# A transformer decoder kernel: negated row maxima kept in spare rows of q, a different order of TensorE work, and a last stage that sums by diagonal products

**Profile.** The page is one execution under the profiler, slowest core; times in us unless marked ns, Lnnn a source line. Parts: engine busy times, 40 slices in busy tenths (PEclk is TensorE's granted clock), DMA queues, the critical chain, the costliest instruction groups (busy, mean ns, idle before and its releaser), DMA issues. The chain is left out here.

```text
span 862.2 us, 18721 instructions
## 1 busy us (share of the span) xinstructions
PE 734.9 (85%) x7143; PEld 455.0 (53%) x7143; DVE 472.2 (55%) x1240; ACT 301.5 (35%) x702; POOL 212.8 (25%) x254
## 2 busy tenths in 40 slices
PE   3899987887799999998999998699699999999900
PEld 2687765665554455665666666377344444444400
DVE  4446655956548887565554555269433333333347
ACT  0123233334420102344334443233265555555400
POOL 7000011113300000000000000145456666665500
PEclk8779998989959999999999999589799999999955
DMA  9400000000097000000000000095122222222272
GB/s 252 138 2 2 2 3 1 3 2 4 2 307 244 0 1 1 2 2 2 2 2 2 2 2 2 22 244 187 37 74 87 87 87 86 87 86 81 71 255 95
DMA packets 47421, 55.32 MB, mean 64 GB/s; under 512 B 6790, under 2 KB 42470, under 8 KB 46630
## 3 DMA queue, kind: packets, MB, share of 16 engines
q1 hardware_dynamic: 37126, 33.72, 13.4%
q0 software_dynamic: 6656, 16.85, 6.2%
q10 hardware_dynamic: 3552, 3.54, 1.4%
HBM read 41.45 MB, written 12.65 MB: 63 GB/s over the span
## 5 line engine op out<-in xcount | busy, mean ns | idle before, releaser
L671 ACT ACTIVATE pt<-bank 128x512 f32<-128x512 f32 x192 | 104.3, 595 | 249.7 <-PE bank L406 249.7
L819 DVE TENSOR_REDUCE nmf<-bank 128x4 f32<-128x512 f32 x192 | 123.5, 685 | 106.0 <-PE bank L378 104.8
L378 PE MATMUL bank<-kk,qT 32*128 32x256 f32 x768 | 114.8, 417 | 12.8 <-ACT pt L671 6.5
L1097 POOL TENSOR_TENSOR rstd<-vare,half 128x1 f32<-128x1 f32 x32 | 18.2, 570 | 387.8 <-DVE vare L882 387.8
L378 PEld LDWEIGHTS bank<-kk,qT 32*128 32x128 f32 x768 | 69.8, 192 | 40.0 <-issue 24.3
L1587 PE MATMUL bank<-wgu,g_xgT 128*64 x256 | 90.8, 478 | 0.0
L1587 PE MATMUL bank<-g_wgu,g_xgT 128*64 128x352 f32 x256 | 90.8, 478 | 0.0
L406 PE MATMUL bank<-nm,sel 32*128 32x128 f32 x768 | 87.8, 348 | 0.0
L390 PE MATMUL bank<-qT,kk 32*128 32x512 f32 x256 | 78.2, 689 | 1.7 <-ACT pt L671 1.2
L1552 POOL DMA_INDIRECT out_rows<-g_og,g_out_row x64 | 63.4, 991 | 58.2 <-DVE g_og L1656 55.1
L406 PEld LDWEIGHTS bank<-nm,sel 32*128 32x128 f32 x768 | 59.6, 198 | 19.5 <-issue 19.5
(11 more groups left out here) (243 smaller groups left out, 1354.6 us busy)
## 6 DMA issues: line engine op xcount, KB each, us to landing
wgu<-in_L_ffn_w_gate SPq DMA_DIRECT2D x4, 1408.0 KB
wgu<-in_L_ffn_w_up SPq DMA_DIRECT2D x4, 1408.0 KB
wd<-in_L_ffn_w_down SPq DMA_DIRECT2D x32, 176.0 KB
g_y<-out_rows SPq DMA_DIRECT2D x4, 768.0 KB, 16.7
g_y<-out_rows ACTq DMA_DIRECT2D x4, 768.0 KB, 17.4
sparse_table<-f_m_re SPq DMA_DIRECT2D x2, 1024.0 KB, 13.0
f_m_re<-sparse_table SPq DMA_DIRECT2D x2, 1024.0 KB, 5.9
f_idx_row<-in_L_ffn_mask_idx SPq DMA_DIRECT2D x1, 1024.0 KB
```

The source lines that it names most:

```text
L378: return pe.matmul(bank, q, k, start=first, stop=r == 1, skip_group_check=True)
L671: act.activation(T.pt[2 * (t % 2) + u][:, :], STB[u][:, :], ACT.Exp, scale=own[v].scale).then_inc(exp_done, 1)
L819: dve.tensor_reduce(T.nmf[v % 2][:, 2 * (c % 2) + u, at:at + 4], SB[u][:, :].rearrange("p (h k) -> p h k", h=4), AX.X, ALU.max, negate=Tru ...
```

**Starting point.**

| | before |
|---|---|
| median of 3 runs | 863.38 us |
| the profiled execution's own time | 863.99 us |
| span of its trace | 862.2 us |
| PE busy | 734.9 us (85%) |
| DVE busy | 472.2 us (55%) |
| ACT busy | 301.5 us (35%) |
| L406 `subtract_max`, 768 matmuls | 87.8 us busy |
| granted TensorE clock, mean | 0.921 |
| granted clock from 837 to 857 us | 0.50 |
| expert rows of the last stage, 6.3 MB | arrive between about 827 and 843 us, near 350 GB/s |

**Computes.**

```
scores = einsum(q, k) * scale                     # causal mask in two of the four attentions
probs  = softmax(scores)                          # exp(scores - row maximum) / sum
out    = einsum(probs, v)
# attention 1 and 4 ("wide"): 16 heads of 16; attention 2 and 3 ("narrow"): 32 query heads of 8, 8 key heads
...
y = x + sum over 6 chosen experts of weight_k * expert_k(x)      # last mixture of experts
result = (y - mean(y)) / sqrt(var(y) + 1e-5)
```

**Modification.** In the narrow units the selection matmuls go. DVE writes the negated maxima straight into rows 16 and 17 of each strip of the staged queries `qs`, which are transposed once more (four transposes instead of one) and copied over `qT` (128x512 instead of 128x128). The keys get a second pair of copies, `kk[:, 256:512]`, with ones in row 16 or 17, so that one matmul gives the transposed scores with the maximum already subtracted. The high and low split is left out for narrow units, and `qs` has three buffers in place of two. Wide units keep `subtract_max`.

TensorE's order: in steps of four-pair hosts `transpose_pv` moves ahead of the second `fill`, `project_out` moves from the third step to the fourth, ahead of the values product, and in two-pair hosts `transpose_att` moves ahead of the values product. ACT and DVE follow (`copy_att`, `normalise`).

The last stage: the tiles 1, 2, 4, 5 and 7 are summed on TensorE, as a product with the identity and six products with diagonal matrices of the weights, made by ACT; 0, 3 and 6 stay on DVE. Each load is cut in two halves, all are issued by SyncE (SP), and statistics, norm and store go tile by tile.

```diff
@@ scores_t, narrow case
-                    pe.matmul(STB[u][:, :], T.kk[v % 3][rows, kind * 128:(kind + 1) * 128], T.qT[v % 3][rows, :],
-                              start=not own[v].causal, stop=False, skip_group_check=True)
+                    return pe.matmul(STB[u][:, :], T.kk[v % 3][rows, 256 + kind * 128:256 + (kind + 1) * 128], T.qT[v % 3][rows, :],
+                                     start=not own[v].causal, stop=True, skip_group_check=True)
@@ fill
-                if t:
+                if t and own[t[0]].wide:
                     for slot in range(4):
                         for u in range(2):
                             last = subtract_max(*t, u, slot)
@@ transpose_maxima
-                pe.wait_ge(nm_split, m + 1)
+                if own[m].wide:
+                    pe.wait_ge(nm_split, nth(m, wide))
+                else:
+                    pe.wait_ge(max_done, 2 * before[m + 1])
                 pe.wait_ge(k_ready, len([p for p in place if p <= place[m] + 1]))
-                pe.transpose(PB[:, 0:128], T.nm[:, :].bitcast(F32), T.ident[:]).then_inc(nmt_done, 1)
+                if own[m].wide:
+                    pe.transpose(PB[:, 0:128], T.nm[:, :].bitcast(F32), T.ident[:]).then_inc(nmt_done, 1)
+                    return
+                for g in range(4):
+                    last = pe.transpose(PB[:, g * 128:(g + 1) * 128], T.qs[m % 3][:, g, :], T.ident[:])
+                last.then_inc(nmt_done, 1)
@@ TensorE's order
             for w, c, count in hosts:
+                if count == 4 and c == 1:
+                    transpose_pv(unit(w - 1))
                 fill(w, c)
...
                 elif count == 2:
+                    transpose_att(unit(w - 1))
                     values(previous(w, c))
                     transpose_maxima(unit(w + 1))
                     transpose_x(unit(w + 3))
-                    transpose_att(unit(w - 1))
                     project_out(unit(w - 1))
...
                 elif c == 1:
-                    transpose_pv(unit(w - 1))
                     transpose_qk(unit(w + 2))
                     project_v(unit(w + 2))
                     values(previous(w, c))
                 elif c == 2:
                     values(previous(w, c))
                     transpose_att(unit(w - 1))
+                else:
                     project_out(unit(w - 1))
-                else:
                     values(previous(w, c))
                     transpose_maxima(unit(w + 1))
                     transpose_x(unit(w + 3))
@@ copy_maxima (ACT)
+                if own[m].wide:
+                    act.activation(T.nm1[:, :], PB[:, 0:128], ACT.Copy).then_inc(nm_copied, 1)
+                else:
+                    act.activation(T.qT[m % 3][:, :], PB[:, :], ACT.Copy).then_inc(nm_copied, 1)
@@ keys (DVE), narrow case: out 128x512 instead of 128x256
+                    dve.tensor_tensor(T.kk[m % 3][:, :].rearrange("p (e k) -> p e k", e=4), PB[:, 0:128].unsqueeze(1).broadcast_to([128, 4, 128]),
+                                      T.kinds[:, 2:6].unsqueeze(2).broadcast_to([128, 4, 128]), ALU.mult).then_inc(k_ready, 1)
@@ maxima (DVE)
+                        g = 2 * (c // 2)
+                        dve.tensor_reduce(T.qs[v % 3][:, g:g + 2, 32 * j + 16:32 * j + 18], SB[u][:, :].rearrange("p (g e k) -> p g e k", g=2, e=2),
+                                          AX.X, ALU.max, negate=True).then_inc(max_done, 1)
@@ combine, the new TensorE and ACT parts
+            for i, t in enumerate(ON_PE):
+                for k in range(TOP):
+                    act.activation(G.diag[:, i, k, :], T.ident[:], ACT.Copy, scale=G.w[:, t, k:k + 1]).then_inc(diag_ready, 1)
...
+            for t in ON_PE:
+                pe.matmul(total(t), T.ident[:], T.x_all[:, t, :], start=True, stop=False, skip_group_check=True)
+            for i, t in enumerate(ON_PE):
+                for k in range(TOP):
+                    if k % half == 0:
+                        pe.wait_ge(diag_ready, i * TOP + k + half)
+                        pe.wait_ge(loaded[t][k // half], 16)
+                    last = pe.matmul(total(t), G.diag[:, i, k, :], G.y[:, t, k, :], start=False, stop=k == TOP - 1, skip_group_check=True)
+                last.then_inc(summed, 1)
```

More of the change, by code:

```diff
@@ L152, in attention @@
     narrow = lambda cfg: not cfg.wide
+    wide = lambda cfg: cfg.wide
     with_out = lambda cfg: cfg.out
@@ L363, in transpose_qk @@
                 for g in range(4):
-                    pe.transpose(PA[:, g * 128:(g + 1) * 128], T.qs[m % 2][:, g, :], T.ident[:])
-                pe.transpose(PB[:, 0:128], T.qs[m % 2][:, 4, :], T.ident[:]).then_inc(t2_done, 1)
+                    pe.transpose(PA[:, g * 128:(g + 1) * 128], T.qs[m % 3][:, g, :], T.ident[:])
+                pe.transpose(PB[:, 0:128], T.qs[m % 3][:, 4, :], T.ident[:]).then_inc(t2_done, 1)
             def scores(v, c, u, r):
@@ L404, in subtract_max @@
                 rows = slice(32 * j, 32 * j + 32)
-                which = slot if own[v].wide else 4 + 2 * slot + c // 2
-                return pe.matmul(STB[u][:, slot * 128:(slot + 1) * 128], T.sel[rows, which, :], T.nm1[rows, :],
+                return pe.matmul(STB[u][:, slot * 128:(slot + 1) * 128], T.sel[rows, slot, :], T.nm1[rows, :],
                                  start=False, stop=slot == 3, skip_group_check=True)
@@ L443, in fill @@
                             for u in range(2):
-                                scores_t(*t, u, r, e)
-                if t:
+                                last = scores_t(*t, u, r, e)
+                                if last:
+                                    last.then_inc(st_done, 1)
+                if t and own[t[0]].wide:
                     for slot in range(4):
@@ L682, in copy_maxima @@
                 act.wait_ge(nmt_done, m + 1)
-                act.activation(T.nm1[:, :], PB[:, 0:128], ACT.Copy).then_inc(nm_copied, 1)
+                if own[m].wide:
+                    act.activation(T.nm1[:, :], PB[:, 0:128], ACT.Copy).then_inc(nm_copied, 1)
+                else:
+                    act.activation(T.qT[m % 3][:, :], PB[:, :], ACT.Copy).then_inc(nm_copied, 1)
             def copy_att(m):
@@ L727, in _ @@
                 elif count == 2:
+                    copy_att(unit(w - 1))
                     copy_maxima(unit(w + 1))
                     copy_xt(unit(w + 3))
-                    copy_att(unit(w - 1))
                 elif c == 0:
@@ L766, in rope @@
                 dve.wait_ge(rope_a, (m - FFN_AT + 1) * 3)
-                dve.wait_ge(pads_cleared, 2)
-                dve.wait_ge(t2_done, nth(m - 2, narrow))
-                out = T.qs[m % 2][:, :, :].rearrange("p g (j z) -> p g j z", z=32)[:, :, :, 0:16]
+                dve.wait_ge(nmt_done, m - 2)
+                out = T.qs[m % 3][:, :, :].rearrange("p g (j z) -> p g j z", z=32)[:, :, :, 0:16]
                 dve.tensor_tensor(out, T.rope_a[:, :].rearrange("p (g j z) -> p g j z", g=5, j=4),
@@ L817, in maxima @@
                     dve.wait_ge(s_done, 2 * (before[v] + c) + u + 1)
-                    at = 4 * (c // 2)
-                    dve.tensor_reduce(T.nmf[v % 2][:, 2 * (c % 2) + u, at:at + 4], SB[u][:, :].rearrange("p (h k) -> p h k", h=4),
-                                      AX.X, ALU.max, negate=True).then_inc(max_done, 1)
+                    j = 2 * (c % 2) + u
+                    if own[v].wide:
+                        at = 4 * (c // 2)
+                        dve.tensor_reduce(T.nmf[v % 2][:, j, at:at + 4], SB[u][:, :].rearrange("p (h k) -> p h k", h=4),
+                                          AX.X, ALU.max, negate=True).then_inc(max_done, 1)
+                    else:
+                        g = 2 * (c // 2)
+                        dve.tensor_reduce(T.qs[v % 3][:, g:g + 2, 32 * j + 16:32 * j + 18], SB[u][:, :].rearrange("p (g e k) -> p g e k", g=2, e=2),
+                                          AX.X, ALU.max, negate=True).then_inc(max_done, 1)
             def split_maxima(m):
-                if not has(m):
+                if not has(m) or not own[m].wide:
                     return
@@ L830, in split_maxima @@
                 dve.tensor_copy(nm[:, :, 0:heads], T.nmf[m % 2][:, :, 0:heads]).then_inc(nm_hi, 1)
-                dve.wait_ge(nm_hi, m + 1)
+                dve.wait_ge(nm_hi, nth(m, wide))
                 dve.tensor_tensor(nm[:, :, heads:2 * heads], T.nmf[m % 2][:, :, 0:heads], nm[:, :, 0:heads].bitcast(F32), ALU.subtract).then_inc(nm_split, 1)
@@ L1031, in _ @@
             dve.tensor_tensor(T.b_k[:], T.b_kk[:].unsqueeze(1).broadcast_to([128, 2, 2]), T.kinds[:, 0:2].unsqueeze(2).broadcast_to([128, 2, 2]), ALU.mult).then_inc(b_k_ready, 1)
-            dve.tensor_copy(T.sel[:], T.rounds[:].unsqueeze(2).broadcast_to([128, 12, 128]))
+            dve.tensor_copy(T.sel[:], T.rounds[:].unsqueeze(2).broadcast_to([128, 4, 128]))
             for i, m in enumerate((T.mask_qk, T.mask_kq)):
@@ L1037, in _ @@
```

(150 more changed lines are left out.)

2 lines of the change are left out of this document (removed).

**Outcome.** Faster: a run takes 3.9% less time than it did.

The change made the kernel faster: 827.2 us (median of 10 runs, 825.23 to 835.62) against 863.39 us (median of 10, 857.41 to 871.11). The ratio is 0.9606, with a 95% interval from 0.957 to 0.9642. A ratio here compares the means of the fast runs and leaves out those in a slower state, such as two of the kernel before at 871 us, so 0.9606 stands for 34.0 us and not for the 36.2 us between the medians, and a median beside a ratio need not divide to it.

A forecast was written before the change was run, and what follows sets the result against it. The prediction took TensorE to bound the narrow attentions. Its terms, 25.6 - 5.5 + 8 + 8, gave about 36 us less, taken as 33 us after some returning waits: 830 us, with a range of 814 to 848 us.

The forecast's parts named there:

- Each of 64 narrow fills 0.40 us shorter, 25.6 us, less 5.5 us for transposes: Narrow attentions: fills without selection matmuls save 25.6 us in all; three more transposes for each of 16 units cost 5.5 us.
- The larger copy of q, counted as nothing: Narrow units: longer copy of q and maxima (596 ns against 283) is offset by the dropped split on DVE.
- These 20 us reach the end, but for a few: Whole kernel: of about 36 us summed gain, some returns as waits for maxima and exponentials, so 33 us was taken.
- The new order is worth 8 us: Narrow attentions: the new order aims at 16.4 us of waits for att and atT; 8 us counted.
- The pulled-up transpose waits for ScalarE's copy in the second attention: Second attention: the values transpose ahead of the second fill waits for the copy, with no projection to cover it.
- The shorter fills no longer cover the maxima: Narrow fills: they no longer cover maxima (1.3 us a pair on DVE) or exponentials (1.1 us on ACT).
- the strongest way to the other side: Uncovered maxima and exponentials, a microsecond's transpose wait per unit and half-clock last-stage products give back all gains: 866 us.
- The last stage gives 8 us: Last stage: with 18 sums on DVE, others on TensorE, the end follows the loads in some 10 us; 8 us counted.
- The rival, TensorE at the half clock through all 35 products: Last stage: its 35 products run at half clock, part of the case where all gains are lost, 866 us.

**Why the prediction was right, and which of its terms were not.**

Measured were 827.2 us where 830 was forecast, in the range of 814 to 848. The cause of the gain is threefold, and each part was measured alone on the kernel before: the new order of TensorE's work gave 12.3 us (ratio 0.9857), the maxima in spare rows of q 12.2 us (0.9859), the new last stage 8.0 us (0.9907). They add up to 32.5 us; all together gave 34.0 (0.9606). Each of these has an interval of some 4 us either way. So the mechanisms held, but that the total came so near was in part luck: one term was too large and another too small.

- *Each of 64 narrow fills 0.40 us shorter, 25.6 us, less 5.5 us for transposes.* The step was right in its mechanism. With the selections gone the values product starts 0.52 us after the second group of transposed scores, where it took 0.92. The busy time of the group (87.8 us for 768 matmuls, 58.5 for 512) would have promised more than double; reading the timeline's starts was the right way. The transposes cost what was forecast: from their start to the next start it is 0.50 us for four (367.48 to 367.98) against 0.17 for one (364.04 to 364.21), 0.33 us a unit where 0.35 was counted. The larger copy of q, counted as nothing, cost a little: the masks that wait for it lie 0.88 us ahead of their scores where it was 0.75. "TensorEngine Tiling (Array Packing)" of the Trainium skill says under Key Properties that different tiles can work in parallel, and this trace agrees: in the kernel before the selections start at 362.57 us while the scores of other strips run to 363.14.

```profile
362.57 0.62 PE L406 MATMUL bank<-nm,sel 32*128 32x128 f32 x2
```

- *These 20 us reach the end, but for a few.* This is the term that was mis-sized: 12.2 us reached it. In attention 3, with the clock at 1.00, the maxima in spare rows alone saved 0.73 us for each unit where 1.25 was expected. The difference is the wait for att, which grew from 3.8 to 7.1 us: DVE's chain of maxima (1.29 us a pair), reciprocal and att no longer hid behind the fill. In the traces of the kernel before and of that with this part alone the two narrow attentions differ by 2.6 and 5.1 us; where the rest of the 12.2 us comes from is not shown, as stretches with the same code differ by several microseconds between traces.
- *The new order is worth 8 us.* Too small: it gave 12.3 us alone, 8.9 of them in attention 3, where both waits (0.69 us for att and 0.56 for atT in one unit) went entirely. The term was taken from the waits of TensorE between 90 and 420 us and left out most of the wide attentions, where the transpose moved ahead of the values product saves as well: the waits for atT were 4.8 us in attention 1 and 5.2 in attention 4 before and 0.9 and 0.6 after, and the two attentions took 3.3 and 2.7 us less. The maxima in spare rows alone left the unit distances there as they were (11.05 us in attention 1, 10.85 in attention 4), the order alone shortened them to 10.60 and 10.27. With only the transpose of the values product put back, the kernel after took 841.8 us (ratio 0.9735), and its attention 3 109.3 us against 103.8.
- *The pulled-up transpose waits for ScalarE's copy in the second attention.* Right: that wait was 9.6 us in 7 waits after. It pushed out a wait for att that had been 7.6 us in 8 waits there, so it neither cost nor gave much in that attention.
- *The shorter fills no longer cover the maxima; this was named as the strongest way to the other side.* It is there, in a small measure. The two gains overlap in attention 3: alone they save 5.1 and 8.9 us, together 11.7 and not 14.0. The stretch after has no recorded wait before a matmul, but the mask matmuls ahead of the scores, which wait for the same banks, lie apart, and their weight loads have 3.7 us of waits for the maxima where it was 1.3: from the first mask to the scores it is 0.45 us where nothing holds them (358.17 to 358.62) and 0.95 where DVE does (363.83 to 364.78), and in a unit 0.95 us more than before. With that the unit adds up: four fills save 1.60 us, two waits 1.25, the transposes take 0.33 and the masks 0.95, which leaves 1.57; measured were 16.36 and 14.75 us from unit to unit, 1.61 less. Taking the maxima over half the keys in the kernel after, with all else on TensorE and ACT as it was, shortened attention 3 by 4.0 us and attention 2 by 5.6; of the 0.66 us that a unit of attention 3 gained, 0.58 lie in these distances. That shows DVE's reductions as the wait that the shorter fills uncovered. "TensorEngine Tiling (Array Packing)" of the Trainium skill warns under PSUM Bottleneck that copying out of PSUM may become the limit once tiling has made TensorE four times as fast. Here matmuls were left out instead and DVE reduces from PSUM, but the trace shows the like: TensorE waits 10.1 us for maxima in attention 2, where it had been 1.5.
- *The last stage gives 8 us.* It did: 8.0 us with the new stage alone, 9.3 between the two traces from the first load to the end. The stage was only measured as a whole, so the share of TensorE's products, of the halved loads and of the norm tile by tile stays open. The rival, TensorE at the half clock through all 35 products, did not come. The granted clock rose from 0.60 between 806 and 811 us to 1.00 from 811 to 816, while the products ran almost without a break. "TensorE: Matmul & The Clock Gate" of the Trainium skill describes under What's actually happening the low clock as the default that activity releases, and this trace agrees.

What stays open is the size of the overlap in attention 2. The clock falls to half there at other times in each trace (133 to 140, 173 to 181 and 235 to 256 us before, 134 to 138 and 226 to 247 after), so differences of a few microseconds in that stage are not to be assigned.

**What to carry to other kernels.**

Price a removed matmul by the starts in the timeline, from its predecessor's to its successor's, not by its group's busy time, when strips of the array work side by side. Then look at what the other engines do in the same step: if DVE and ACT need nearly as long as TensorE, the saved time turns into a wait, and if a mask or another small matmul stands between, that wait may be listed at its weight load and not at a matmul. Issuing a transpose early, so that the copy behind it runs beside a block of independent work, can be worth as much as removing work: here the new order gave 12.3 us and the matmuls left out 12.2. When such an order is priced, count its waits in every stage that it touches.

**What the runs showed of the hardware.**

A stretch of attention with the same code repeats to 0.1 us in the traces of two kernels when the granted clock is 1.00 (attention 3, 115.5 us twice), while the time of the whole program moves with the clock: executions of the kernel after took 825.23 us at a mean clock of 0.956 and 835.62 us at 0.936. The stretch ahead of the first unit's copy took 58.6 us at a mean clock of 0.77 in the trace of the kernel before and 55.4 us at 0.81 in that of the kernel with only the new last stage, with the same code there. A kernel with less work for TensorE can therefore show a smaller gain in total than in its stages, as the one without selections did (6.8 us in attention 3 alone, 5 us in total). In the last stage loads cut in halves and issued all by one engine moved the same 350 GB/s as whole tiles issued by two.
